# Two weight loads and a list fill moved out of attention, and DMA transfers reordered, in an attention and mixture-of-experts kernel

**Trace summary.** The page is one execution under the profiler, slowest core; times in us unless marked ns, Lnnn a source line. Parts: engine busy times, 40 slices in busy tenths (PEclk is TensorE's granted clock), DMA queues, the critical chain, the costliest instruction groups (busy, mean ns, idle before and its releaser), DMA issues.

```text
span 1201.7 us, 25442 instructions; the slowest of 8 cores (1170.2 to 1201.7 us)
## 1 busy us (share of the span) xinstructions
PE 1068.1 (89%) x9028; PEld 708.2 (59%) x9028; DVE 642.2 (53%) x1342; ACT 404.4 (34%) x552; POOL 357.3 (30%) x376
## 2 busy tenths in 40 slices
PE   2876787998999996999979999886999899979996
PEld 1655565857676764758465754464566565736572
DVE  1655558544564643644546547562746365355726
ACT  2987788524243432516152512111010000101010
POOL 3112122021323231222213141331515153334534
PEclk9988778899999998999989999988999899989998
DMA  8988898797869698949977668586989698969831
GB/s 192 175 196 211 194 202 181 176 354 183 150 111 162 117 152 147 158 113 161 141 155 146 141 208 313 146 301 141 169 205 247 179 182 233 257 154 184 199 110 66
DMA packets 92854, 216.69 MB, mean 180 GB/s; under 512 B 20019, under 2 KB 40627, under 8 KB 90294
## 3 DMA queue, kind: packets, MB, share of 16 engines
q0 software_dynamic: 44960, 114.86, 53.1%
q1 hardware_dynamic: 42630, 88.97, 24.9%
q10 hardware_dynamic: 5136, 11.14, 2.7%
HBM read 237.86 MB, written 110.23 MB: 290 GB/s over the span
## 4 chain that ended last, share of the span: by engine, by line
PE 52%; DMA 22%; DVE 8%; issue 6%; ACT 5%; SPq 4%; POOL 2%; DVEq 0%; ACTq 0%; POOLq 0%
PE ps L869 12%; PE ps L835 10%; PE ps L972 9%; PE ps L1371 7%; PE ps L1360 6%; DMA xg_d<-hi,si_s 6%; DMA z<-xg_d 5%; ACT es L427 4%; DMA sb<-srcP 4%; SPq L1240 3%; DMA y_d<-sf 3%; DMA sf<-srcP 2%; DMA srcb<-srcTB 2%; PE ps L471 1%; DVE st_s L314 1%
## 5 line engine op out<-in xcount | busy, mean ns | idle before, releaser
L835 PE MATMUL ps<-ut,w_s 128*128 128x256 bf16 x2048 | 240.6, 277 | 6.5 <-ACT hq L727 4.8
L869 PE MATMUL ps<-w_s,hq 128*128 128x512 bf16 x1024 | 226.1, 379 | 0.0
L835 PEld LDWEIGHTS ps<-ut,w_s 128*128 128x128 bf16 x2048 | 199.8, 99 | 33.8 <-issue 7.1
L427 ACT ACTIVATE es<-ps,negm_s 128x1280 bf16<-128x1280 f32 x128 | 161.0, 1336 | 47.8 <-PE ps L471 47.2
L320 POOL TENSOR_TENSOR rs_s<-vee_s,mh_s 128x1 f32<-128x1 f32 x88 | 82.8, 940 | 291.7 <-DVE vee_s L317 291.2
L869 PEld LDWEIGHTS ps<-w_s,hq 128*128 128x128 bf16 x1024 | 98.3, 98 | 120.5 <-issue 6.8
L1371 PE MATMUL ps<-xt,w1e 128*128 128x320 bf16 x896 | 136.5, 307 | 22.9 <-DVE ab L1457 22.9
L1413 ACT ACTIVATE sg<-ps 128x640 bf16<-128x640 f32 x56 | 39.4, 704 | 339.5 <-PE ps L1360 299.0
L727 ACT ACTIVATE hq<-ps,b1t_s 128x256 bf16<-128x256 f32 x256 | 118.3, 474 | 87.4 <-PE ps L835 86.2
L972 PE MATMUL ps<-w2e,ab 128*128 128x512 bf16 x640 | 139.9, 379 | 1.5 <-DVE ga L1480 1.2
L1360 PE MATMUL ps<-xt,w1e 128*128 128x320 bf16 x896 | 131.7, 300 | 0.0
(11 more groups left out here) (136 smaller groups left out, 1039.0 us busy)
## 6 DMA issues: line engine op xcount, KB each, us to landing
pw_d<-mw POOLq DMA_DIRECT2D x15, 2048.0 KB, 20.2
w_s<-w POOLq DMA_DIRECT2D x16, 1024.0 KB, 14.9
w1e<-pw_d SPq DMA_DIRECT2D x4, 4096.0 KB, 17.3
w1e<-mw POOLq DMA_DIRECT2D x12, 1024.0 KB, 17.8
xg_d<-hi ACTq DMA_DIRECT2D x1, 10880.0 KB, 49.5
sf<-srcP SPq DMA_DIRECT2D x20, 512.0 KB, 8.7
w2e<-pw_d SPq DMA_DIRECT2D x5, 2048.0 KB, 14.2
z<-xg_d SPq DMA_DIRECT2D x28, 320.0 KB
```

What stands on the lines that cost most here:

```text
L427: se.activation(self.ES[:, n % NES, :].rearrange("p (h k) -> p h k", h=2), src, AF.Exp, bias=self.NEGM).then_inc(self.s_p, 1)
L835: mm = te.matmul(PS[:, HBANK[n % 4], 0:256], self.W1[:, dc, 128 * hc:128 * hc + 128], self.UT[:, dc, :], start=(dc == 0), stop=(dc == DC - 1))
L869: mm = te.matmul(PS[:, 4 + 2 * k + hf, :], self.HQ[:, hc, 128 * k:128 * k + 128], self.W2[:, hc, 512 * hf:512 * hf + 512], start=False, st ...
```

**Old kernel.**

- time, median of 3 runs: 1200.51 us (1197.16 to 1202.17)
- profiled execution, its own time: 1203.27 us
- its span on the slowest core (core 5): 1201.7 us
- spans of the eight cores: 1170.2 to 1201.7 us
- attention / feed-forward / experts on core 5: about 0 to 217 / 217 to 731 / 731 to 1202 us

**Computes.**

```python
p    = softmax(scores within |key - query| <= 256)
x1   = layernorm(src + p @ v)
ff   = relu(x1 @ W1 + b1) @ W2 + b2              # 1024 -> 4096 -> 1024
x    = layernorm(src + layernorm(x1 + ff))
w, i = top_2(softmax(x @ Wg.T + bg));  w = w / sum(w)
for e in range(8):                               # each with its own weights
    gate, up = split(x @ w1[e].T)                # 1024 -> 2 x 1024
    acc += combine[:, e] * ((silu(gate) * up) @ w2[e].T)
out  = layernorm(x + acc)
```

**Patch.** Loads 12 and 13 of the weights (half of W2's second half) move from the last two attention tiles to the start of the feed-forward stage, where loads 14 and 15 already were. The lists' fill starts after the last hidden chunk of block 0 and no longer after chunk 12. In each block the one precast that stood ahead of the scatters is issued behind them, and the numbers of precasts behind the first tile's end change. Among the experts, SyncE's queue takes an expert's rows and lists ahead of the preloaded weights. At the start SyncE's row loads wait for two of the key tiles and no longer for five. Four accumulator memsets move from the first expert to the end of the feed-forward stage, and the gather behind them moves from the expert's third tile to its fourth.

```diff
@@ sp_attention
-        for kt in range(5):
+        for kt in (2, 0):
             sy.wait_ge(self.c_key[kt], 16)
@@ pool_attention
             if i < 12:
                 self.load_w(i)
-            elif i >= 14:
-                self.load_w(i - 2)
@@ pool_ffn
-        self.load_w(14)
-        self.load_w(15)
+        for i in range(12, 16):
+            self.load_w(i)
...
             if b > 0:
                 self.pool_post(2 * b - 1)
-                if b + 1 < NB:
-                    self.precast(n)
-                    n += 1
                 self.scatter(2 * b - 2)
                 if b + 1 < NB:
                     self.pool_prep(2 * b + 2)
                 self.scatter(2 * b - 1)
                 if b + 1 < NB:
                     self.pool_prep(2 * b + 3)
+                    self.precast(n)
+                    n += 1
...
-            for x in range((1, 1, 2, 1, 2, 1, 1, 0)[b]):
+            for x in range((0, 1, 2, 2, 2, 1, 1, 0)[b]):
                 self.precast(n)
                 n += 1
...
+        self.acc_stored(ge)
+        ge.wait_ge(self.t_ff, NT)
+        for k in range(TA, 8):
+            ge.memset(self.GA[k], 0.0).then_inc(self.p_zero, 1)
@@ act_ffn
-                if n == 12:
+                if n == NHC - 1:
                     se.wait_ge(self.v_hii, 3)
                     se.dma_start(out=self.d_xg.rearrange("(t p) c -> p t c", p=128),
...
@@ sp_experts
         for e in range(2, E):
-            if e in PRE:
-                sy.wait_ge(self.t_up, DC * e)
-                self.sp_w1e(e)
-                sy.wait_ge(self.t_o, CT * (e - 1))
-                self.sp_w2e(e)
             sy.wait_ge(self.v_xt, CT * e)
             self.load_z(e)
...
             self.load_xg(e)
+            if e in PRE:
+                sy.wait_ge(self.t_up, DC * e)
+                self.sp_w1e(e)
+                sy.wait_ge(self.t_o, CT * (e - 1))
+                self.sp_w2e(e)
@@ pool_experts
-                if e == 0 and t == 2:
-                    self.rows_scattered(ge)
-                    self.acc_stored(ge)
-                    ge.wait_ge(self.t_ff, NT)
-                    for x in range(TA, 8):
-                        ge.memset(self.GA[x], 0.0).then_inc(self.p_zero, 1)
+                if e == 0 and t == 3:
                     ge.wait_ge(self.p_zero, 8)
                     ge.wait_ge(self.c_xgb, 16)
                     self.gather(0, TA, self.d_acc, self.r_tok)
@@ pool_dense (a branch taken only if an expert's list overflows)
+        ge.wait_ge(self.p_zero, 8)
```

**Forecast.** The prediction took TensorE to bound the kernel, busy 1068 of 1201.7 us. Its terms summed as 1200.5 - 29 - 8 - 4 + 8 + 2 = 1169.5 us; it predicted 1169 us, range 1143 to 1192.

**Effect.** New time over old: 1.0073, so slower.

The changed kernel takes 1211.44 us (median of 20 runs), the kernel before 1202.59 us in the runs beside them: a ratio of 1.0073, 95% interval 1.0047 to 1.01. The change makes the kernel slower by 0.7%. The profiled execution took 1213.15 us.

A forecast was written before the change was run, and what follows sets the result against it.

The forecast's parts named there:

- The gain among the experts: Experts' stage: all three waits for the next expert's rows go, 22.9 us plus 6 us of clock, in all 29 us.
- the 2 us of clock: Experts' stage: about 2 us per removed wait comes back, as the group after it ran 4.42 us against 2.17 us.
- The wait for the weights: Block 0, first half: four weight loads need perhaps 38 us against 29.8 us, so TensorE waits about 8 us.
- The feed-forward blocks: Two scatter waits, 16.2 us: one precast leaves from in front, three per block remain in blocks 2 to 4; 8 us gained.
- The earlier row loads at the start: Start of the kernel: the earlier row loads should give 4 us.
- the late fill: Block 1: the fill, starting some 18 us later, may hold ScalarE, costing 2 us.
- The way to slower that the prediction named: Weight loads hold TensorE 15 us, late fill and GpSimd queue 10 us in each of two blocks, experts gain nothing: about 1212 us.
- Its third part: Experts, in the way to slower: their waits turn into waits for weights that arrive later, so nothing is gained.

**Why the prediction was wrong.**

The main cause of the slowdown is that bulk transfers were moved onto the path in the feed-forward stage. Moving two 1 MB weight loads behind attention made TensorE wait 11 to 18 us for them in block 0, depending on the core, and giving block 3 a third precast stretched a third block from 62 to 75 us. Together they cost more than the reordering among the experts gained. With the two loads put back and the old numbers of precasts, all else kept, the kernel took 0.9846 (0.9824 to 0.9868) of the time before; with the whole change 1.0073 (1.0047 to 1.01).

**The gain among the experts was forecast at 29 us and came out at about 7 us.** The mechanism was right: with rows ahead of weights on SyncE's queue, and nothing else changed, the kernel took 0.9941 (0.9906 to 0.9976) of the time before, and the wait for the next expert's rows vanished. (The traces give 13.7 us on the mean of the cores, but against an execution of the kernel before whose cores took 14 us longer on average than in other executions of it.) The term was mis-sized because its 22.9 us were read on core 5 alone, the slowest core of the profiled execution. The same line on core 4 of the kernel before, and the spans of the two:

```profile
PE ps L1371 <- DVE ab L1457: 3.1, 1, 3.1
core 4: 1200.5 us, clock 0.948
core 5: 1201.7 us, clock 0.944
```

Core 4 ended 1.2 us before core 5 with only 3.1 us of this wait. So the time of the slowest core couldn't fall by 22.9 us: with each core's wait of this line taken off its span, core 4 is the slowest at 1197.4 us. That is 4.3 us less, or about 6 us with the 2 us of clock that the prediction gave to each wait, an estimate from these rows and near the 7 us measured. On the mean of the eight cores the wait was 8.6 us.

**The wait for the weights was forecast at 8 us and measured at 14.2 us on the mean.** The prediction let four loads take about 38 us and set against them the 29.8 us of the first half of block 0. The overlap was right, the 38 us were too few: on the mean of the cores the last of the four landed 42.7 us after the first was issued, and 44.1 us after TensorE had begun the half. Two loads had left next to no slack before: they took 28.7 us by the same measure, and on six of the eight cores TensorE already waited 1.0 to 3.6 us for the last, as the chain of core 3 shows.

```profile
221.09 28.43 DMA w_s<-w
250.46 13.93 PE ps L869 x64
```

It landed at 221.09 + 28.43 = 249.5 us, and TensorE began at 250.5 us. On core 5, which the prediction read, the last load landed 0.3 us before TensorE came to it. So nearly all that two more loads take is waited for: moved alone, with the lists' fill still beside them, they lengthened block 0's first half by 20.5 us and the kernel to 1.0163 (1.011 to 1.0216). Attention, which lost these loads, ended no earlier (217.3 against 217.5 us), so they had been free there.

**The feed-forward blocks were forecast 8 us shorter and came out 11.8 us longer (17.8 us against the kernel with only the new order among the experts, whose blocks are the old ones); this is the step that failed by sign.** The prediction counted 8 us for taking one precast per block from in front of the scatters, and said that three per block "remain" in blocks 2 to 4. The two waits for the scatters (16.2 us) did go, but block 3 had only two precasts before, one ahead of the scatters and one behind its first tile; the change gives it a third, and to this the prediction gave no cost. The kernel before showed the price: its 16.2 us were two waits, one for each of the two blocks that had three. With the old numbers put back alone the stretch behind block 3 went (75 to 62 us) and the kernel took 0.9974 (0.9934 to 1.0014). The chain of the changed kernel shows how it works: SyncE's 0.5 MB loads of residual and input rows take their time beside the precasts, and VectorE, GpSimd and ScalarE wait in turn until TensorE does. The residual load (SyncE's 0.5 MB that block 5 needs) took 14.57 us with the added precast in block 3 and 6.24 us without. On what the queues share the Trainium skill says, in "DMA: Bandwidth & Descriptors", section "Issuing engines are not separate DMA queues", that transfers started by ScalarE, SyncE or GpSimd run on the same 16 DMA engines and interleave. The two loads agree with it: the precasts are on GpSimd's queue, the loads on SyncE's.

**The new place of the precast was not the harm.** With the precast ahead of the scatters again and the new numbers kept, the kernel took 1.0125 (1.0077 to 1.0173), and TensorE's three waits were again for the scatters, 32.1 us on the slowest core. The new place makes the average core some 6 us slower (1198.6 against 1192.7 us) but leaves the slowest only 11.2 us above the average instead of 16.1 us, so the time is the same within 1 us.

**The smaller terms.** The earlier row loads at the start were forecast at 4 us; the feed-forward stage began 2.1 us earlier on the mean. The 2 us for the late fill were not found as a wait in the changed kernel. (The fill was never in attention, as the title has it: it starts 16 us later within block 0.)

**The way to slower that the prediction named** was nearly what happened: 15 us for the four loads and stretched blocks from a crowded queue, 1212 us. It had a chance of 0.06. Its third part, experts that gain nothing because they wait for later weights, did not come, and its 20 us in two blocks were one block stretched by 13 us; that its total came within 1 us of the time is partly luck.

Left open: with the two weight loads alone put back the ratio fell only from 1.0073 to 1.0018 (0.9976 to 1.0059); with the old numbers of precasts put back first, putting back the loads took it from 0.9974 to 0.9846. In microseconds both steps are alike, 1211.4 to 1195.2 us and 1193.6 to 1178.3 us, and agree with the 15 us of the traces. The kernel before was 7 us slower beside the changed kernel than beside the kernels of the experiments; why isn't known, and with the faster time the change's own loss would be nearer 1.3%, had the changed kernel kept its time there, which wasn't measured.

**What to carry to other kernels.**

A transfer moved out of a stage that didn't feel it is paid nearly in full where it lands, if the deadline there has no slack; read that slack from when the last transfer lands, on every core. Size a wait that you mean to remove on every core too: where the time is that of the slowest core, removing a wait on one core gains no more than the time by which that core ends after the next. And when bulk transfers are spread over repeating blocks, count them per block before and after: one more in a block that was just in time stretched the whole block by 13 us here, though the small loads stood on another queue.

**What the runs showed of the hardware.**

Not expected was how much a bulk transfer on one engine's queue slows small ones on another's. With the old numbers of precasts put back into the changed kernel, the 0.5 MB residual load for the first tile of block 5 on SyncE's queue took 6.24 us where GpSimd had issued two precasts since the same load one block earlier, and 14.57 us at the same place in the changed kernel, where it had issued three, each writing 2 MB. In these two kernels and the kernel before, on all eight cores, the load for the first tile of blocks 3 to 7 took 3.8 to 7.1 us after two precasts and 10.9 to 17.2 us after three. Where the trace has the precasts' landings, every slow one starts while a precast is under way that lands 5 to 16 us later, and no fast one beside a precast with more than 4 us to go. On core 5 of the changed kernel the load of 14.4 us starts at 554.0 us, with a precast from 542.3 to 569.0 us; the 6.24 us load starts at 537.5 us, when the last precast, issued at 519.5 us, had landed at 534.0 us.

Four weight loads of 1 MB, issued within 2.25 us, had all landed 38.6 us after the last one's issue on core 3 of the changed kernel; two had landed after 28.43 us on the same core before, where the 10.9 MB fill started 11 us behind them.
